# Third of four layers: the next rows turned ahead of the last Horner step, the last layer's weights moved, the last group's halves interleaved

**Profile.** One profiled execution on the slowest core, in us unless ns is written; L12 is line 12 of the kernel. 1 busy time (PEld: TensorE's weight loads), 2 busy tenths in 40 slices (PEclk: granted clock), 3 DMA queues, 4 the chain that ended last, 5 costly groups with the idle time before them and its releaser, 6 DMA issues. The chain is left out here.

```text
span 1140.7 us, 25192 instructions
## 1 busy us (share of the span) xinstructions
PE 1047.0 (92%) x9258; PEld 761.3 (67%) x9258; DVE 761.1 (67%) x3620; ACT 490.8 (43%) x1083; POOL 402.6 (35%) x545
## 2 busy tenths in 40 slices
PE   5888999999998699669999999999999999999788
PEld 3435888888887243347677776777777777777576
DVE  3684888888887332366767667676676766766268
ACT  2384777777776100224343343433434343343200
POOL 0153666666665100012232333323233232332331
PEclk8797999999999799769999999999999999999979
DMA  8000000000000000000000000000000000000012
GB/s 171 1 0 2 2 3 3 2 4 2 3 3 2 1 1 1 10 0 1 1 2 1 2 1 1 1 1 2 1 1 2 1 1 1 1 1 1 1 41 111
DMA packets 10317, 11.02 MB, mean 10 GB/s; under 512 B 3668, under 2 KB 8020, under 8 KB 10196
## 3 DMA queue, kind: packets, MB, share of 16 engines
q1 hardware_dynamic: 8820, 8.84, 3.0%
q10 hardware_dynamic: 1376, 0.59, 0.3%
HBM read 5.14 MB, written 4.19 MB: 8 GB/s over the span
## 5 line engine op out<-in xcount | busy, mean ns | idle before, releaser
L1591 PE MATMUL quad<-theta,nat 128*128 128x512 f32 x512 | 240.8, 593 | 0.0
L734 POOL TENSOR_TENSOR nat<-nat,arena 128x512 f32<-128x512 f32 x128 | 131.5, 1049 | 43.7 <-DVE arena L792 39.9
L1599 PEld LDWEIGHTS quad<-flat 128*128 128x128 f32 x768 | 104.7, 190 | 54.5 <-ACT flat L1397 31.7
L1599 PE MATMUL quad<-flat 128*128 128x128 f32 x768 | 123.7, 284 | 9.5 <-ACT flat L1397 9.5
L1591 PEld LDWEIGHTS quad<-theta,nat 128*128 128x128 f32 x512 | 87.5, 191 | 61.7 <-issue 61.7
L792 DVE CUSTOM_DVE_ANT_0 nat<-quad,arena 128x128 f32<-128x128 f32 x512 | 111.2, 283 | 1.9 <-PE quad L878 1.9
L1397 ACT ACTIVATE flat<-quad 128x256 f32<-128x256 f32 x192 | 73.4, 382 | 75.2 <-PE quad L1599 60.5
L751 ACT ACTIVATE nat<-bank 128x512 f32<-128x512 f32 x128 | 73.0, 597 | 65.5 <-PE bank L886 65.5
L1358 POOL COPY img<-flat 64x256 f32<-64x256 f32 x64 | 25.3, 395 | 193.9 <-DVE nat L1502 178.0
L886 PE MATMUL bank<-const,nat 128*128 128x128 f32 x512 | 73.3, 276 | 8.7 <-ACT nat L751 8.0
L756 ACT ACTIVATE nat<-nat 128x512 f32<-128x512 f32 x128 | 77.2, 634 | 4.7 <-POOL nat L734 4.7
(11 more groups left out here) (391 smaller groups left out, 2338.6 us busy)
## 6 DMA issues: line engine op xcount, KB each, us to landing
out<-nat SPq DMA_DIRECT2D x16, 256.0 KB, 2.0
const<-in_constants ACTq DMA_DIRECT2D x1, 400.5 KB, 3.2
arena<-in_L_conv_Ws SPq DMA_DIRECT2D x1, 240.0 KB
flat<-arena SPq DMA_DIRECT2D x3, 32.0 KB, 4.4
nat<-in_x SPq DMA_DIRECT2D x4, 0.2 KB, 12.1
arena<-in_L_conv_Wq ACTq DMA_DIRECT2D x1, 32.0 KB, 6.5
arena<-in_L_conv_Wk ACTq DMA_DIRECT2D x1, 32.0 KB, 6.3
arena<-in_L_conv_Wv ACTq DMA_DIRECT2D x1, 32.0 KB, 6.0
```

Source lines behind the costliest of these rows:

```text
L734: pool.tensor_tensor(scored, scored, of_head(least[b], h).broadcast_to([128, ROWS, L]), ALU.subtract).then_inc(lowered, 1)
L1591: return pe.matmul(m.quad[:, n, :], vT[:, col(n)], m.theta[:, part, :], start=(part == 0), stop=False, skip_group_check=True)
L1599: last = pe.matmul(m.quad[:, row, place * C:(place + 2) * C], a8[g % 2][:, col(row)], zs[half][k % 2][:, n, :], start=False, stop=(k == 2) ...
```

**Old kernel.**

| | us |
|---|---|
| median of three executions (1138.61 to 1141.44) | 1138.73 |
| span of the profiled execution | 1140.7 |
| TensorE (PE) busy | 1047.0 |
| VectorE (DVE) busy | 761.1 |
| ScalarE (ACT) busy | 490.8 |
| GpSimd (POOL) busy | 402.6 |
| TensorE's mean granted clock, share of full speed | 0.951 |

**Task.**

```python
def _L2_conv_ref(patch_tokens, theta_w, alpha_raw, k):
    def _build_A(pt, k):
        x = pt - pt.mean(axis=-1, keepdims=True)
        x = x / (pt.std(axis=-1, ddof=1, keepdims=True) + 1e-06)
        corr = jnp.einsum('bnpd,bnqd->bnpq', x, x) / (D - 1 + 1e-06)
        _, idx = jax.lax.top_k(corr, k + 1)
        mask = jnp.zeros_like(corr).at[bi, ni, pi, idx].set(1.0)
        A = corr * mask
        A = 0.5 * (A + jnp.swapaxes(A, -1, -2))
        A = A + jnp.eye(P, dtype=A.dtype)
        deg = jnp.clip(A.sum(-1), 1e-06, None)
        dinv = deg ** (-0.5)
        return dinv[..., :, None] * A * dinv[..., None, :]
    def _rhs(A, L, theta_w, alpha_raw, x):
        alpha = jnp.minimum(jax.nn.softplus(alpha_raw), 2.0)
        diff = alpha * jnp.einsum('bnpr,bnrd->bnpd', L, x)
        react = jnp.einsum('bnpr,bnrd->bnpd', A, x) @ theta_w.T
        return diff + react
    # 8 Runge-Kutta steps of fourth order with L = I - A, then relu
...
def _L3_conv_ref(X, Ws, Wm, bm):
    L = lambda v, i: v @ Ws[i - 1]
    # rows, columns, diagonal of X and their means, each times one of 15 weights
    ret = L(X, 10) + L(X.transpose(0, 2, 1, 3), 11)
...
    return jax.nn.relu(ret @ Wm + bm)
...
x = x + _L0_conv_ref(_gn(x), ...)
x = x + _L1_conv_ref(_gn(x), ...)
x = x + _L2_conv_ref(_gn(x), L2_conv_theta_w, L2_conv_alpha_raw, 8)
x = x + _L3_conv_ref(_gn(x), L3_conv_Ws, L3_conv_Wm, L3_conv_bm)
```

**Change tried.**

- In the steady groups TensorE turns the next group's rows (`turn_xs(p + 1)`) ahead of the last Horner step of the first half, instead of at the start of the next stage.
- At the start of the layer the first rows are turned ahead of the last layer's weights; these weights are turned behind the first rows, and multiplied in stage 0 behind the first correlations. ScalarE's copies of them move along.
- The second half of the last group (`LAST`) is evaluated beside the first half, step by step, instead of one stage later.
- The last group's copies into `rows3` and `cols3` are shared: GpSimd makes two, ScalarE two, and VectorE adds to `colsum`.

```diff
--- before.py
+++ after.py
@@ -1336,6 +1336,10 @@
 
         return m.flat[:, PAIR * g:PAIR * (g + 1)]
 
+    def of_half(g, e):
+
+        return x_of(g)[e * C:(e + 1) * C, :].rearrange("p (t j) -> p t j", t=HALF)
+
     def stage(s):
 
         inside = lambda g: g if 0 <= g < GROUPS else None
@@ -1353,10 +1357,12 @@
                     pool.wait_ge(laid, g)
                 pool.wait_ge(x3_ready, g + 1)
                 for e in range(2):
-                    half = slice(e * C, (e + 1) * C)
-                    source = x_of(g)[half, :].rearrange("p (t j) -> p t j", t=HALF)
-                    step(pool.tensor_copy(m.rows3[:, ROWS * g + e:ROWS * (g + 1):2, :], source))
-                    step(pool.tensor_copy(m.cols3[:, :, ROWS * g + e:ROWS * (g + 1):2].rearrange("p j t -> p t j"), source))
+                    if g < GROUPS - 1 or e == 0:
+                        step(pool.tensor_copy(m.rows3[:, ROWS * g + e:ROWS * (g + 1):2, :], of_half(g, e)))
+                    if g < GROUPS - 1 or e == 1:
+                        step(pool.tensor_copy(m.cols3[:, :, ROWS * g + e:ROWS * (g + 1):2].rearrange("p j t -> p t j"), of_half(g, e)))
+                if g == GROUPS - 1:
+                    return
                 pool.tensor_tensor(m.colsum, m.colsum, x_of(g), ALU.add).then_inc(laid, 1)
 
             for s in range(-1, GROUPS + 3):
@@ -1366,7 +1372,8 @@
                     if c is not None:
                         pool.wait_ge(a2_ready, c + 1)
                     lay(s - 3)
-                    pool.wait_ge(laid, s - 2)
+                    if s - 3 < GROUPS - 1:
+                        pool.wait_ge(laid, s - 2)
                 if c is not None:
                     pool.wait_ge(h4_ready, c + 1)
                     if c >= 2:
@@ -1397,25 +1404,22 @@
                     act.activation(kept, m.quad[:, HALF * half:HALF * (half + 1), place * C:(place + 2) * C],
                                    ACT.Copy).then_inc(z_ready[half], 1)
 
+            def keep_kinds(half):
+                act.wait_ge(ws_turned, half + 1)
+                cols = slice(512 * half, min(512 * (half + 1), KINDS * C))
+                act.activation(m.k3_wsT[:, cols], m.quad[0:C, half, 0:cols.stop - cols.start], ACT.Copy).then_inc(ws_kept, 1)
+
+            LAST = GROUPS - 1
             for s in range(-1, GROUPS + 2):
                 p, c, r, a = stage(s)
                 if a is not None:
                     if a >= 4:
                         act.wait_ge(held_ready, a - 3)
                     act.activation(yT[a % 4], x_of(a), ACT.Identity, scale=m.scale2[:, :], bias=m.shift2[:, :]).then_inc(y_ready, 1)
-                if s == -1:
-                    for half in range(2):
-                        act.wait_ge(ws_turned, half + 1)
-                        cols = slice(512 * half, min(512 * (half + 1), KINDS * C))
-                        act.activation(m.k3_wsT[:, cols], m.quad[0:C, half, 0:cols.stop - cols.start], ACT.Copy).then_inc(ws_kept, 1)
-                if s == 0:
-                    for half in range(2):
-                        act.wait_ge(w_made, half + 1)
-                        cols = slice(512 * half, min(512 * (half + 1), KINDS * C))
-                        act.activation(m.k3_w[:, cols], m.quad[0:C, 2 + half, 0:cols.stop - cols.start], ACT.Copy).then_inc(w_kept, 1)
                 if r is not None:
                     keep_z(r, 0, 3)
-                    keep_z(r, 1, 0)
+                    if r < LAST:
+                        keep_z(r, 1, 0)
                 if p is not None:
                     act.wait_ge(xs_turned, p + 1)
                     act.activation(xsT, B[2][:, 0:PAIR], ACT.Copy).then_inc(xsT_ready, 1)
@@ -1424,7 +1428,7 @@
                     if c > 0:
                         act.wait_ge(a4_made, c)
                     act.activation(h2, B[0][:, :], ACT.Copy, scale=0.5).then_inc(h2_ready, 1)
-                if r is not None:
+                if r is not None and r < LAST:
                     keep_z(r, 1, 1)
                 if c is not None:
                     act.wait_ge(v12_made, c + 1)
@@ -1436,7 +1440,12 @@
                     act.activation(cor.rearrange("p (t e x) -> p e t x", t=HALF, e=2),
                                    m.duo[:, :, 0:PAIR].rearrange("p e (t x) -> p e t x", t=HALF),
                                    ACT.Copy, scale=1.0 / (C - 1 + 1e-6)).then_inc(cor_ready, 1)
-                if r is not None:
+                if s == 0:
+                    for half in range(2):
+                        act.wait_ge(w_made, half + 1)
+                        cols = slice(512 * half, min(512 * (half + 1), KINDS * C))
+                        act.activation(m.k3_w[:, cols], m.quad[0:C, 2 + half, 0:cols.stop - cols.start], ACT.Copy).then_inc(w_kept, 1)
+                if r is not None and r < LAST:
                     keep_z(r, 1, 2)
                 if c is not None:
                     act.wait_ge(a4_made, c + 1)
@@ -1453,12 +1462,16 @@
                     if c is not None:
                         act.wait_ge(v12_made, c + 1)
                     act.activation(yn[a % 2], B[2][:, 0:PAIR], ACT.Copy).then_inc(yn_ready, 1)
+                if s == -1:
+                    keep_kinds(0)
                 if c is not None:
                     act.wait_ge(v34_made, c + 1)
                     act.activation(v34T, B[1][:, :], ACT.Copy).then_inc(v34_ready, 1)
                 if a is not None:
                     act.wait_ge(measured, a + 1)
                     act.activation(std, mv[:, :, 1], ACT.Sqrt, scale=C / (C - 1)).then_inc(std_ready, 1)
+                if s == -1:
+                    keep_kinds(1)
                 if p is not None:
                     act.wait_ge(deg_ready, p + 1)
                     if p > 0:
@@ -1466,9 +1479,13 @@
                         act.wait_ge(square_inv_ready, 2 * p)
                     act.activation(dsq, deg, ACT.Sqrt).then_inc(dsq_ready, 1)
                 if c is not None:
-                    keep_z(c, 0, 0)
-                    keep_z(c, 0, 1)
-                    keep_z(c, 0, 2)
+                    for k in range(3):
+                        keep_z(c, 0, k)
+                        if c == LAST:
+                            keep_z(c, 1, k)
+            act.wait_ge(x3_ready, GROUPS)
+            act.activation(m.cols3[:, :, ROWS * LAST:GROUPS * ROWS:2].rearrange("p j t -> p t j"), of_half(LAST, 0), ACT.Copy)
+            act.activation(m.rows3[:, ROWS * LAST + 1:GROUPS * ROWS:2, :], of_half(LAST, 1), ACT.Copy)
 
         @block.vector
         def _(dve):
@@ -1579,6 +1596,8 @@
                     dve.wait_ge(x3_ready, r + 1)
                     dve.bn_stats(m.stats[:, 6 * r:6 * r + 6], x_of(r))
                     dve.tensor_reduce(m.rowsum[:, HALF * r:HALF * (r + 1)], x_of(r).rearrange("p (t j) -> p t j", t=HALF), AX.X, ALU.add)
+            dve.wait_ge(laid, GROUPS - 1)
+            dve.tensor_tensor(m.colsum, m.colsum, x_of(GROUPS - 1), ALU.add)
 
         @block.tensor
         def _(pe):
@@ -1609,13 +1628,16 @@
                                      start=False, stop=True, skip_group_check=True)
                 last.then_inc(summed, 1)
 
-            def kind_weights():
+            def turn_kinds():
 
                 pe.wait_ge(m.sem("l3_loaded"), 16 * 3)
                 for half, ks in enumerate((range(0, 8), range(8, KINDS))):
                     for k in ks:
                         last = pe.transpose(m.quad[0:C, half, col(k - 8 * half, C)], m.k3_ws[:, col(k, C)], ident64)
                     last.then_inc(ws_turned, 1)
+
+            def kind_weights():
+
                 for half, ks in enumerate((range(0, 8), range(8, KINDS))):
                     pe.wait_ge(ws_kept, half + 1)
                     for k in ks:
@@ -1623,22 +1645,28 @@
                                          start=True, stop=True)
                     last.then_inc(w_made, 1)
 
+            def turn_xs(p):
+
+                pe.wait_ge(xs_ready, p + 1)
+                for t in range(HALF):
+                    last = pe.transpose(B[2][:, col(t)], xs[:, col(t)], ident)
+                last.then_inc(xs_turned, 1)
+
+            LAST = GROUPS - 1
             for s in range(-1, GROUPS + 2):
                 p, c, r, a = stage(s)
-                if s == -1:
-                    kind_weights()
-                if p is not None:
-                    pe.wait_ge(xs_ready, p + 1)
-                    for t in range(HALF):
-                        last = pe.transpose(B[2][:, col(t)], xs[:, col(t)], ident)
-                    last.then_inc(xs_turned, 1)
+                if s == 0:
+                    turn_xs(0)
                 if c is not None:
                     pe.wait_ge(a1_ready, c + 1)
                     if c > 0:
                         pe.wait_ge(a8_ready, c)
                     square(a1, cor).then_inc(a2_made, 1)
+                if s == 1:
+                    turn_xs(1)
                 if r is not None:
```

(15 more changed lines are left out.)

**Predicted.** TensorE was taken to bound the steady groups, gapless but for one wait per group. Gains of 5.4 (steady), 4.5 (head) and 3.6 us (tail) sum to 13.5, from 1138.7 to 1125.2 us, range 1121.5 to 1131.0.

**Effect.** Faster: a run takes 1.1% less time than it did.

| | before | after |
|---|---|---|
| median, us | 1138.67 (1137.92 to 1141.44) | 1127.51 (1125.67 to 1129.23) |
| ratio of after to before, 95% interval | | 0.989 (0.9871 to 0.9909) |
| span of the profiled execution, us | 1140.7 | 1123.5 |
| PE / DVE / ACT / POOL busy, us | 1047.0 / 761.1 / 490.8 / 402.6 | 1045.2 / 761.8 / 493.0 / 401.3 |
| mean granted clock of TensorE | 0.951 | 0.965 |

The kernel became 11.2 us faster by the medians; the ratio makes it 12.5 us (1138.67 x 0.011). The work of the engines stayed what it was, so time was taken out of waits.

What follows compares the result with a forecast made beforehand.

Steps and rivals of the forecast that it cites:

- The steady term: Steady groups: turning the next rows inside the wait for ScalarE's copy saves 0.18 us in each of 30 groups, 5.4 us.
- the discount for the second half's first Horner step: Steady groups: part of about 0.2 us per group may be lost there, its operand's copy ending only just in time; 0.18 counted.
- The start: Layer head: first rows turned at about 476.3 instead of 480.80, weight products put into the top-k wait; 4.5 us gained.
- The end: Layer tail: last group's halves interleaved, about 1.9 us, and GpSimd's five operations split over three engines, 1.7 us; together 3.6.
- rows that come late: Steady groups: late turned rows delay the Horner chain 0.6 us in each of 30 groups, giving 1149 us; slower: chance 0.02.

**Why the prediction was right, and where its terms were off.**

The time came out inside the predicted range, faster by 12.5 us (ratio 0.989) where 13.5 us were predicted. Three times are compared below, all inside the third layer: the start, from its first activation to ScalarE's first Horner copy of group 0; the 31 stages from there to the same copy of the last group; and the end, from there to the next layer's first operation of VectorE. Together they went from 606.60 to 593.53 us, 13.07 us less.

1. *The steady groups were the larger part, and the reason was the one given.* The prediction said that TensorE runs there without a gap but for one wait for ScalarE's copy, and that the next rows' turning, 0.22 us of issue, disappears if it is put into that wait. A stage went from 17.92 to 17.70 us. With this part alone the kernel took 1133.39 us where the one before took 1140.12 (ratio 0.9941, 0.992 to 0.9963), and its 31 stages together 6.41 us less. That the wait and not TensorE's own issue sets this point was tested by turning the rows twice there: the 31 stages took 548.06 us with one turning and 548.06 with two. The hidden turning is the main cause of the gain: 6.4 us of the 13.07 us that the layer lost, about half of it.

2. *The steady term was set somewhat too low:* 0.18 us for each of 30 groups, 5.4 us, against 0.21 and 6.4 measured. The step that failed is the discount for the second half's first Horner step, whose operand's copy does not move. The loss is there: that step's four products show 0.66 us instead of 0.61, and the closing sum behind it starts 0.50 us after it instead of 0.45. It is given back a little later: from the correlations to the products behind them it is 0.65 us (794.96 to 795.61) where it was 0.69 (806.10 to 806.79), so nearly the whole 0.22 us of the turning is kept.

3. *The start was set too high:* 4.5 us against 3.8. The first rows were indeed turned 4.6 us earlier, and the weights' products vanished into the wait for the top-k. What failed is the step that 4.5 us earlier at the first rows are 4.5 us earlier at the end. TensorE's clock stood at half (1.2 GHz, 0.50 in the stretches) at the start of the layer in both kernels and rose to full (2.4 GHz) at nearly the same distance from it, 27.0 us before and 26.7 after. Group 0's squaring was brought forward by even 6.4 us (from 24.0 to 17.6 us behind the layer's first activation, because it no longer stands behind the turning of group 1), but from there to the first products with `theta` it then took 9.2 us instead of 6.1. Of the 3.12 us between them 2.26 are the clock: the products of `yn` took 1.97 us instead of 1.09, the second squaring 2.08 instead of 1.16, the turning behind it 1.06 instead of 0.60. The other 0.86 us are the new order, both times at the half clock: from the squaring to the products of `yn` it took 4.28 us instead of 3.42, mostly because ScalarE copies the turned rows of group 1 ahead of the square, and their turning now stands behind the squaring. 0.6 us came back after that. 6.4 - 3.1 + 0.6 is 3.8 us within rounding. With the start alone changed this stretch was the same 34.42 us long, and the kernel took 1134.91 us (ratio 0.9963, 0.9946 to 0.998). The Trainium skill, "TensorE: Matmul & The Clock Gate", under "What's actually happening", says that "the default state is throttled, and activity releases the throttle". By that rule work moved ahead of the rise is bought at half speed, and the durations above agree. That activity brings the rise about is not seen here: after the change TensorE was busy for 8.44 of the 9.00 us in front of the rise, with the clock at 0.50, and the rise moved by 0.3 us only, where the squaring had moved by 6.4.

4. *The end was set too high:* 3.6 us (1.9 for the two halves of the last group side by side, 1.7 for the shared laying down) against 2.9. The two sizes were nearly right: side by side the last group's block of finished rows is ready 1.8 us earlier, and the sharing alone shortened the end from 13.95 to 12.03 us, by 1.9. The step that failed is that the block's 1.9 us would all reach the end of the layer: GpSimd, which lays the blocks down one after the other, was put as free. The block before is itself finished later, 5.70 us behind the last group's first Horner copy instead of 3.77, since its own last products now stand in TensorE's queue behind the last group's added steps and their waits. The last block then comes 2.8 us behind it instead of 6.5, and GpSimd takes over 3 us to lay one down: it is still at the block before and takes up the last one 0.80 us after it is ready instead of 0.16. That is so without the sharing too: the halves side by side alone brought 1.15 us instead of 1.8. With both parts the end takes 11.05 us.

5. *The parts add up.* The steady part alone took 6.48 us from the layer, the start 3.72, the halves side by side 1.01 and the shared laying down 1.99: 13.20 us, against 13.07 for all together. That the predicted 13.5 us came this near is in part luck: a term that was 1.0 us too small stood beside two that were 0.7 us too large each.

6. *The way it might have ended slower, rows that come late, did not occur.* In a steady stage after the change the rows are ready at 791.69 and their first weight load starts at 792.01: 0.32 us of slack, where the prediction had put some 0.3. That load starts while the products in front of it are still running (791.90 to 792.28). The Trainium skill, "TensorE: Matmul & The Clock Gate", under "Architectural detail: the array is 16× 32×32, not 1× 128×128", says that TensorE's queue can pull weight loads ahead of products in flight; the trace agrees here, and behind the copy it shows the limit of it: the Horner step's load and its first product both start at 792.54, when the copy is done.

**What to carry to other kernels.**

Where an engine is busy nearly throughout, look for the one wait that comes back in every stage, and put work in front of it whose operands are ready by then and which now stands behind it: the gain is that work's issue time, times the stages, as long as the wait is longer. Work brought forward to where TensorE's clock is still at half is worth less than the time it moved by: of 6.4 us at group 0's squaring 2.3 went to the half clock. Before a result that is ready earlier is counted in full, ask which engine takes it up and what that engine is doing at that moment: of 1.8 us at the last block 1.15 arrived.

**What the runs showed of the hardware.**

- The layers ahead of the change, the same in all these kernels, took 469.33 to 477.39 us in seven profiled executions. In the first 40 us the mean granted clock was 0.79 in four of them and 1.00 in three, and between 40 and 100 us 0.83 to 0.97. One execution therefore says nothing on a change of a few microseconds in its total time, while a steady stage repeated to 0.02 us. The kernel before took 1136.56 to 1144.45 us in 22 executions.
- At the half clock TensorE was busy for 8.44 of 9.00 us before its clock rose in the kernel after, and for 3.43 of 3.50 us in the kernel before, while the rise came at nearly the same distance from the layer's start. In all seven profiled kernels that distance was 26.7 to 27.0 us, though group 0's squaring began 24 us behind the layer's start in four of them and 17.6 us behind it in three. In the kernel that turns the rows twice the rise came at 27.0 us instead of 26.7 and the start took 34.59 us instead of 34.42. What sets that moment stays open.
- Between ScalarE's finished copy and the start of the weight load that waited for it lay 0.06 us (803.45 to 803.51, and 792.48 to 792.54).
